# Evicting the FFN product on ScalarE and adding it in memory

**Profiler page.** The page is one execution under the profiler, slowest core; times in us unless marked ns, Lnnn a source line. Parts: engine busy times, 40 slices in busy tenths (PEclk is TensorE's granted clock), DMA queues, the critical chain, the costliest instruction groups (busy, mean ns, idle before and its releaser), DMA issues.

```text
span 509.6 us, 9901 instructions
## 1 busy us (share of the span) xinstructions
PE 450.4 (88%) x3485; PEld 328.2 (64%) x3485; DVE 400.4 (79%) x1107; ACT 297.1 (58%) x643; POOL 372.6 (73%) x381
## 2 busy tenths in 40 slices
PE   3468999999999999999999999999999997828674
PEld 2325686767676768585868686868677776617562
DVE  4787778888888888887888888888887755368996
ACT  1258475757565756575857575858575765333330
POOL 3469687878796868687878787878787763118884
PEclk9788999999999999999999999999999998878996
DMA  8728364745463737382747384648443302002545
GB/s 282 225 51 197 89 152 122 136 116 134 92 159 75 168 60 177 71 181 52 185 71 189 72 188 84 167 108 151 121 86 56 73 21 64 1 0 82 202 170 206
DMA packets 111552, 61.62 MB, mean 121 GB/s; under 512 B 103808, under 2 KB 104704, under 8 KB 109456
## 3 DMA queue, kind: packets, MB, share of 16 engines
q1 hardware_dynamic: 110624, 59.79, 47.6%
q10 hardware_dynamic: 880, 1.21, 0.9%
HBM read 27.43 MB, written 8.39 MB: 70 GB/s over the span
## 4 chain that ended last, share of the span: by engine, by line
PE 64%; DVE 20%; ACT 6%; issue 4%; DMA 3%; POOL 1%; ACTq 0%; SPq 0%; POOLq 0%; DVEq 0%
PE banks L880 7%; PE banks L932 6%; PE banks L949 6%; PE banks L951 6%; PE banks L950 6%; PE banks L933 5%; PE banks L957 4%; PE banks L959 4%; PE banks L958 4%; PE banks L967 4%; PE banks L968 4%; PE banks L979 3%; PE banks L980 3%; DVE x L861 3%; DVE r_parts L856 3%
## 5 line engine op out<-in xcount | busy, mean ns | idle before, releaser
L363 POOL TENSOR_TENSOR r_parts<-h,r_parts 128x512 f16<-128x512 f32 x64 | 75.7, 1184 | 26.6 <-ACT r_parts L453 24.7
L438 ACT ACTIVATE v<-x,rows 128x256 f32<-128x256 f32 x64 | 34.6, 589 | 67.9 <-POOL rows L355 67.9
L949 PE MATMUL banks<-w_hi,rT_hi 128*128 128x256 f16 x256 | 70.5, 275 | 3.2 <-DMA rT_lo<-r_parts 3.1
L951 PE MATMUL banks<-w_hi,rT_lo 128*128 128x256 f16 x256 | 70.6, 276 | 0.0
L950 PE MATMUL banks<-w_lo,rT_hi 128*128 128x256 f16 x256 | 70.6, 276 | 0.0
L359 POOL TENSOR_TENSOR rT_lo<-rT_hi,rT_lo 128x512 f16<-128x512 f32 x32 | 37.3, 1166 | 37.5 <-ACT rT_lo L443 37.5
L967 PE MATMUL banks<-rT_lo,H 128*128 128x256 f16 x256 | 58.4, 277 | 2.3 <-POOL rT_lo L359 2.3
L880 PE MATMUL banks<-u_hi,H 128*128 128x257 f16 x256 | 57.8, 283 | 2.2 <-DVE H L600 2.2
L968 PE MATMUL banks<-rT_lo,H 128*128 128x256 f16 x256 | 58.4, 277 | 0.0
L425 ACT ACTIVATE m_hi<-banks,rows 128x256 f16<-128x256 f32 x64 | 28.9, 472 | 50.0 <-DVE rows L606 50.0
L979 PE MATMUL banks<-m_hi,HT 128*128 128x256 f16 x256 | 56.8, 273 | 0.0
(11 more groups left out here) (160 smaller groups left out, 1210.2 us busy)
## 6 DMA issues: line engine op xcount, KB each, us to landing
v<-in_adj_dram SPq DMA_DIRECT2D x16, 1024.0 KB, 5.9
x<-in_x_dram SPq DMA_DIRECT2D x16, 512.0 KB, 6.7
out_dram<-x SPq DMA_DIRECT2D x16, 512.0 KB, 2.6
v<-in_L_gnn_W_dram SPq DMA_DIRECT2D x2, 512.0 KB, 11.5
rT_hi<-r_parts SPq DMA_TRANSPOSE x64, 3.2
rT_lo<-r_parts SPq DMA_TRANSPOSE x64, 2.4
b_all<-in_L_gnn_b_dram ACTq DMA_DIRECT2D x1, 256.0 KB, 6.9
v<-in_L_gnn_gamma_dram ACTq DMA_DIRECT2D x1, 256.0 KB, 7.9
```

Of the source, the lines that this page charges most:

```text
L363: nc.gpsimd.tensor_tensor(r_lo[:, t, :], h[:, t, :], r_hi[:, t, :], ALU.subtract).then_inc(r_lo_done, 1)
L949: nc.tensor.matmul(dst, rT_hi[:, t, k, :], w2_hi[:, k, :], start=(k == 0), stop=False)
L951: ins = nc.tensor.matmul(dst, rT_lo[:, t, k, :], w2_hi[:, k, :], start=False, stop=(k == FT - 1))
```

**Starting point.**

| what | value |
|---|---|
| median of 3 runs | 511.23 us (509.72 to 511.27) |
| time of the profiled execution | 511.72 us |
| its span | 509.6 us |
| TensorE busy, 200 to 400 us (graph stages) | 198.19 of 200 us, granted clock 1.00 |
| FFN stage, 464 to 499 us: VectorE busy | 34.58 of 35 us |
| the same: TensorE busy | 24.59 us, granted clock 1.00 |
| the same: GpSimd, ScalarE busy | 30.36 us, 13.37 us |
| the same: DMA engines' share | 0.45, 180 GB/s |
| 499 to 509.6 us: TensorE granted clock | 0.58 |
| store of one graph (512 KB), issue to landing | 2.6 us median |

**Reference program.**

```python
x = x + _L0_gnn_ref(_layernorm(x), adj, W1, b1, gamma, beta, W2, b2)   # x1
v = _layernorm(x)
x_scale = 448 / max(abs(v))            # over all 16 graphs
w_scale = 448 / max(abs(weight))
res = fp8(v * x_scale) @ fp8(weight.T * w_scale).T
x = x + res * (1 / x_scale * (1 / w_scale))
```

**Patch.** ADDED is 14. In the graph stages SyncE stores x1 of graph n-2 in step n, for the first 14 graphs. In the FFN stage ScalarE evicts the scaled product of these graphs over x1 in SBUF, and a DMA issued by GpSimd adds it to what is stored. The last two graphs are added on VectorE and stored as before. GpSimd subtracts only the low half of a graph, once the rounding term of the next graph is done, and VectorE the high half. TensorE's program changes only in the semaphores that it waits for.

```diff
--- before.py
+++ after.py
@@ -26,6 +26,7 @@
     assert (TILES, DT, FT) == (4, 2, 4) and G >= 16 and W2.shape == (D, F) and ffn_w.shape == (D, D)
     PAIRS = TILES // 2
     SLOTS = 3
+    ADDED = G - 2
     EPS = 1e-5
     FP8_MAX = 448.0
     AMAX_FLOOR = 1e-12
...
@@ -262,6 +264,10 @@
                 if t == 0:
                     wait(sp, p2_psum, TILES * g)
                 sp.dma_start_transpose(rT_lo[:, t, :, :], r_lo[:, t, :]).then_inc(rT_lo_in[t], 16)
+
+            def store_x1(g):
+                sp.wait_ge(x1_done, TILES * (g + 1))
+                sp.dma_start(out_dram[g], x1[:, g, :, :]).then_inc(x1_stored, 16)
 
             fetch_x(0)
             fetch_adj(0)
@@ -279,6 +285,8 @@
                     fetch_adj(n + 2)
                 if live(n + 3):
                     fetch_x(n + 3)
+                if n >= 2:
+                    store_x1(n - 2)
                 if live(n):
                     for t in range(TILES):
                         transpose_r_hi(n, t)
@@ -287,10 +295,11 @@
 
             for n in range(G):
                 step(n)
-            for g in range(G):
-                sp.wait_ge(y_done, g + 1)
+            for g in range(ADDED, G):
+                sp.wait_ge(out_done, g - ADDED + 1)
                 sp.dma_start(out_dram[g], x1[:, g, :, :]).then_inc(out_stored, 16)
-            sp.wait_ge(out_stored, 16 * G)
+            sp.wait_ge(x1_stored, 16 * ADDED)
+            sp.wait_ge(out_stored, 16 * (G - ADDED))
 
 
         @block.gpsimd
@@ -397,12 +406,17 @@
             for n in range(G + 2):
                 step(n)
 
-            for n in range(G):
-                pool.wait_ge(q_sum_done, n + 1)
-                wait(pool, y_psum, n - 1)
-                for k in range(DT):
-                    part = slice(C * k, C * (k + 1))
-                    nc.gpsimd.tensor_tensor(qT[n % 2][:, k, :], q_sum[n % 2][:, part], q_rounder[n % 2][:, part], ALU.subtract).then_inc(q_done, 1)
+            for n in range(G + 2):
+                if live(n):
+                    pool.wait_ge(q_sum_done, n + 1)
+                    wait(pool, y_psum, n - 1)
+
+                    pool.wait_ge(q_rounder_done, min(n + 2, G))
+                    nc.gpsimd.tensor_tensor(qT[n % 2][:, 0, :], q_sum[n % 2][:, 0:C], q_rounder[n % 2][:, 0:C], ALU.subtract).then_inc(q_low_done, 1)
+                if 0 <= n - 2 < ADDED:
+                    pool.wait_ge(y_done, n - 1)
+                    nc.gpsimd.dma_start(out_dram[n - 2], x1[:, n - 2, :, :], accum_op=ALU.add).then_inc(out_added, 16)
+            pool.wait_ge(out_added, 16 * ADDED)
 
 
         @block.scalar
@@ -550,11 +564,23 @@
                 step(n)
 
             act.wait_ge(ffn_scales_done, 1)
-            for n in range(G):
+            def ffn_abs(n):
                 act.wait_ge(vT_psum, n + 1)
                 wait(act, q_rounder_done, n - 1)
                 nc.scalar.activation(q_abs[n % 2], vT_banks[n % 2].rearrange("p k c -> p (k c)"), ACT.Abs,
                                      scale=ffn_scale[:, 8:9]).then_inc(q_abs_done, 1)
+
+            def ffn_out(n):
+                if n == 0:
+                    act.wait_ge(x1_stored, 16 * ADDED)
+                act.wait_ge(y_psum, n + 1)
+                nc.scalar.activation(x1[:, n, :, :].rearrange("p k d -> p (k d)"), y_banks[n % 2].rearrange("p b c -> p (b c)"), ACT.Copy,
+                                     scale=ffn_scale[:, 7:8]).then_inc(y_done, 1)
+
+            for n in range(G):
+                ffn_abs(n)
+                if n >= 2:
+                    ffn_out(n - 2)
 
 
         @block.vector
@@ -846,23 +872,36 @@
             link(nc.vector.reciprocal(ffn_scale[:, 5:6], ffn_scale[:, 4:5]))
             link(nc.vector.tensor_tensor(ffn_scale[:, 7:8], ffn_scale[:, 5:6], ffn_scale[:, 6:7], ALU.mult))
 
-            def ffn_step(n):
-                par = n % 2
-                if live(n):
-                    dve.wait_ge(q_abs_done, n + 1)
-                    wait(dve, q_done, DT * (n - 1))
-                    nc.vector.tensor_scalar(q_rounder[par], q_abs[par], ROUND_FLOOR * ROUND_UP, None, ALU.max).then_inc(q_rounder_done, 1)
-                    dve.wait_ge(q_rounder_done, n + 1)
-                    nc.vector.scalar_tensor_tensor(q_sum[par], vT_banks[par].rearrange("p k c -> p (k c)"), ffn_scale[:, 4:5],
-                                                   q_rounder[par], ALU.mult, ALU.add).then_inc(q_sum_done, 1)
-                if live(n - 2):
-                    dve.wait_ge(y_psum, n - 1)
-                    row = x1[:, n - 2, :, :].rearrange("p k d -> p (k d)")
-                    nc.vector.scalar_tensor_tensor(row, y_banks[par].rearrange("p b c -> p (b c)"), ffn_scale[:, 7:8], row,
-                                                   ALU.mult, ALU.add).then_inc(y_done, 1)
-
-            for n in range(G + 2):
-                ffn_step(n)
+            def ffn_rounder(n):
+                dve.wait_ge(q_abs_done, n + 1)
+                wait(dve, q_low_done, n - 1)
+                wait(dve, q_high_done, n - 1)
+                nc.vector.tensor_scalar(q_rounder[n % 2], q_abs[n % 2], ROUND_FLOOR * ROUND_UP, None, ALU.max).then_inc(q_rounder_done, 1)
+
+            def ffn_sum(n):
+                dve.wait_ge(q_rounder_done, n + 1)
+                nc.vector.scalar_tensor_tensor(q_sum[n % 2], vT_banks[n % 2].rearrange("p k c -> p (k c)"), ffn_scale[:, 4:5],
+                                               q_rounder[n % 2], ALU.mult, ALU.add).then_inc(q_sum_done, 1)
+
+            def ffn_subtract(n):
+                dve.wait_ge(q_sum_done, n + 1)
+                wait(dve, y_psum, n - 1)
+                nc.vector.tensor_tensor(qT[n % 2][:, 1, :], q_sum[n % 2][:, C:2 * C], q_rounder[n % 2][:, C:2 * C], ALU.subtract).then_inc(q_high_done, 1)
+
+            def ffn_last_out(n):
+                dve.wait_ge(y_psum, n + 1)
+                row = x1[:, n, :, :].rearrange("p k d -> p (k d)")
+                nc.vector.scalar_tensor_tensor(row, y_banks[n % 2].rearrange("p b c -> p (b c)"), ffn_scale[:, 7:8], row,
+                                               ALU.mult, ALU.add).then_inc(out_done, 1)
+
+            ffn_rounder(0)
+            for n in range(G):
+                ffn_sum(n)
+                ffn_subtract(n)
+                if live(n + 1):
+                    ffn_rounder(n + 1)
+            for n in range(ADDED, G):
+                ffn_last_out(n)
 
 
         @block.tensor
@@ -1046,7 +1085,8 @@
                 ins.then_inc(vT_psum, 1)
 
             def product(g):
-                pe.wait_ge(q_done, DT * (g + 1))
+                pe.wait_ge(q_low_done, g + 1)
+                pe.wait_ge(q_high_done, g + 1)
                 wait(pe, y_done, g - 1)
                 for t in range(TILES):
                     for k in range(DT):
```

More of the change, by code:

```diff
@@ L223, in adjacency_gnn_then_fp8_ffn @@
         row_amax_done, row_amax_T, ffn_scales_done = sem("row_amax_done"), sem("row_amax_T"), sem("ffn_scales_done")
-        vT_psum, q_abs_done, q_rounder_done, q_sum_done, q_done = (
-            sem("vT_psum"), sem("q_abs_done"), sem("q_rounder_done"), sem("q_sum_done"), sem("q_done"))
-        y_psum, y_done, out_stored = sem("y_psum"), sem("y_done"), sem("out_stored")
+        vT_psum, q_abs_done, q_rounder_done, q_sum_done, q_low_done, q_high_done = (
+            sem("vT_psum"), sem("q_abs_done"), sem("q_rounder_done"), sem("q_sum_done"), sem("q_low_done"), sem("q_high_done"))
+        y_psum, y_done, x1_stored, out_added, out_done, out_stored = (
+            sem("y_psum"), sem("y_done"), sem("x1_stored"), sem("out_added"), sem("out_done"), sem("out_stored"))
         block = ctx.enter_context(nc.Block())
```

**After the run.** Slower: a run takes 0.91% more time than it did.

The changed kernel took 515.86 us (median of 4 runs, 515.25 to 517.77) against 510.48 us (median of 4, 509.44 to 511.27). The ratio is 1.0091, with a 95% interval of 1.0048 to 1.0133 (the two medians alone give 1.0105): slower by about 5 us.

What follows compares the result with a forecast made beforehand. The prediction took VectorE as the last stage's limit before, and a ring of 3.0 us per graph after. Its terms +2, +1 and -1.2 us made about +1.8, plus 1 us allowed for transfers: 513.8 us, range 508.5 to 522.

Steps and rivals of the forecast that it cites:

- the ring: Last stage, TensorE, ScalarE, VectorE: evicting product n-1 before the magnitude of n+2 makes 6.0 us per two graphs, 3.0 each.
- +2 us over the graphs: Last stage: 3.0 us per graph against 2.86 over some 13 graphs adds 2 us.
- +1 us at the first eviction: Start of the last stage: the first eviction delays the third rounder, about +1 us.
- VectorE's own limit: Last stage: with half a subtraction (about 0.6 us) replacing the 1.28 us addition, VectorE alone could go at about 2.35 us per graph.
- -1.2 us for the last GpSimd half: End of the last stage: the last graph loses one of two GpSimd halves, saving 1.2 us.
- the +1 us allowed for the transfers: Kernel end: GpSimd's per-graph transfers, reading and adding in memory, may queue up; not priced from rows, +1 us allowed.
- the forecast's way to the other side: Last stage: ring shorter than read, VectorE's 2.35 us holds, saving 0.5 us on 13 graphs, 1.2 at end: 504 us; faster 0.16.
- Early stores of x1 hide behind TensorE: Graph stages: the stores of x1 should cost nothing, as TensorE is 99% busy there.
- TensorE's clock: Last stage: if the granted clock fell from 1.00 to its lower level, the ring would lengthen by about 2 us.

**Why the prediction was right, and where it was off.**

The forecast was slower, 513.8 us; the median was 515.86, inside the range of 508.5 to 522. The direction and the ring came out, the size only in part: the forecast adds 2.6 us to the kernel before, and the medians are 5.4 us apart. By stretches it had about +3 us ahead of the last sum (measured +2.71), -1.2 from there to the last addition (-0.46) and +1 behind it (+3.43). Its rounded terms (+2, +1, -1.2, +1) give 2.8 us and 514.0; 513.8 comes out with 1.8 for the first.

**The main cause of the slowdown** is two bounds that replaced that of VectorE, which limited the last stage before. First, ScalarE evicts product n-1 ahead of the magnitude of graph n+2, which closes a ring through TensorE, ScalarE and VectorE. It turns in 5.96 us per two graphs, 2.98 us per graph, where VectorE took 2.85 before. Second, the transfer that adds in memory fills the 16 DMA engines (share 1.05, before 0.47), so the end of the kernel waits for them: last addition to end 7.76 us instead of 4.33. With the eviction one turn later alone the FFN stage went from 59.54 to 56.12 us, with the transfer writing instead of adding alone to 57.79, with both to 47.24; before the change it was 53.86. So either bound alone leaves the kernel slower than before, and whole runs agree: 1.0042 (1.0013 to 1.0071) with only the adding transfer in the way, 1.0080 (1.0050 to 1.0109) with only the ring, 0.9867 (0.9821 to 0.9913) with neither. The two kernels with the writing transfer leave the addition of x1 out: they show where the time goes and could not replace the changed one.

**The ring through three engines, forecast at 6.0 us for two graphs from the durations of its links before the change: right.** The trace shows 5.96. Moving the eviction one turn back freed it at once: 2.40 us per graph.

**+2 us over the graphs and +1 us at the first eviction: nearly right.** From the sum of graph 3 to that of graph 15 the kernel took 35.73 us instead of 34.19, +1.54. The step from sum 2 to sum 3, where the first eviction stands in the way, took 4.25 us instead of 2.85, +1.40: the magnitude of graph 3, whose transposes ended at 461.26 us, started behind the eviction of product 0 at 463.25. The part ahead of it was 0.23 us shorter. That is the +2.71 us before the last sum.

**VectorE's own limit, forecast at about 2.35 us: right, once nothing else was in the way.** It was 2.39 us with the eviction one turn back and the transfer writing. The forecast says that 1.28, 1.28 and 0.43 us fill the 2.86 us from sum to sum before; they add up to 2.99, as neighbouring records overlap a little (the starts lie 1.20, 1.20 and 0.46 us apart). The half subtraction, estimated at 0.6 us, took 692 ns. The Trainium skill, "VectorE: DVE Perf Modes", section on the TRN2 errata, gives (N+151)/0.96 for an fp32 tensor-tensor operation, 691 ns for 512 columns; the trace agrees with 692 ns, here with one operand and the result in bf16.

**-1.2 us for the last GpSimd half: too much.** The stretch from last sum to last addition became 0.46 us shorter. GpSimd's issue of an adding transfer took 0.87 us and stood in its queue ahead of the last subtraction. This term was read from GpSimd's arithmetic alone, without the new work in its queue.

**The step that failed in size is the +1 us allowed for the transfers.** The stretch behind the last addition grew by 3.43 us. What one transfer takes can be estimated from the profile's page, where GpSimd's 14 transfers have a queue of their own. These are its lines for the changed kernel, for the one with the eviction one turn back, and for the one with the writing transfer alone:

```profile
q0 software_dynamic: 2016, 7.34, 8.2%
q0 software_dynamic: 2016, 7.34, 7.6%
q0 software_dynamic: 2016, 7.34, 3.6%
```

The share of 16 engines' span over 14 transfers is 8.2% of 513.5 us / 14 = 3.0 us for an adding transfer, 7.6% of 513.2 us / 14 = 2.8 us with the eviction one turn back, and 3.6% of 514.4 us / 14 = 1.3 us for a plain one. At one every 2.98 us the engines are just full. The last two adding transfers and the two stores behind them are issued within 5.2 us (501.8 to 507.0) and need about 8.6 us of the engines by these figures, so they queue: the stores take 6.6 and 5.9 us to land instead of 2.6 to 3.1. At one every 2.40 us they fall behind by about 0.4 us a graph, and landings grew from 5.6 to 12.4 us. So the forecast's way to the other side, about 504 us if VectorE's own rate held, was missing a condition: it needed both the eviction one turn back and a transfer that only writes. That kernel took 505.45 us; with the eviction one turn back and the adding transfer it was 514.62. The Trainium skill, "DMA: Bandwidth & Descriptors", section "Rules for kernel authors", says that an accumulating DMA reads its destination and writes it later. That fits the doubled engine time; that the reading of the destination is what costs it was not tested by itself.

**Early stores of x1 hide behind TensorE: nothing speaks against it.** Put alone into the kernel before, they gave a ratio of 1.0014 (0.9987 to 1.0041), so a cost of up to 2 us is not excluded, and the FFN stage took 53.83 us instead of 53.86.

**TensorE's clock, whose fall in this stage the forecast kept for the upper end of its range, stayed up while the ring turned:** the granted clock was 1.00 from 464 to 499 us with TensorE busy 22.25 of 35 us.

**What to carry to other kernels.**

When work moves to an idle engine, ask what now stands behind it in that engine's queue: here a 1.1 us eviction on ScalarE, which had been busy 13.37 of 35 us, closed a ring over two graphs. Add the ring up from the trace, link by link, and divide by the buffers in flight; the busiest engine's total is only a lower bound. Moving an addition into a DMA is not free either: compare the DMA engines' share per transfer with the time per tile that you hope for, and watch how the time from issue to landing develops (5.6 to 12.4 us here with a transfer every 2.40 us): the backlog is paid at the end.

**What the runs showed of the hardware.**

- An adding transfer of 512 KB took 2.8 to 3.0 us of all 16 DMA engines, a plain one of the same bytes, queue and issuer 1.3 us. The rate in the page's GB/s (184 in both) does not show it, the share of the DMA engines does (1.05 against 0.46).
- GpSimd was occupied 0.87 us by the issue of an adding transfer and 0.57 us by that of a plain one.
- TensorE stood at a granted clock of 0.50 (1.2 GHz) for the first part of the stage in every one of these kernels, and came back to 1.00 (2.4 GHz) at different times: from 461 to 466 us it was 0.79 in the kernel before, 0.99 in the changed one, 0.50 in each of the two with one edit and 0.86 in the one with both. In the changed kernel it fell between 450 and 452 us (0.70 there, 0.50 in the next 2 us), in the 4.72 us for which TensorE stood ahead of the transpose for the scale. With it the time to the last sum differed by 0.9 us between the changed kernel and the one with the plain transfer alone, at the same 5.96 us per two graphs.
